# Four graph layers in one kernel: layer 0 scheduled in another order, dummy matmuls in five places, maxima by halving

**Profile.** How to read it: one execution, slowest core, us unless ns; L and a number is a source line. 1 busy time by engine, 2 the same in 40 slices (tenths; PEclk the granted TensorE clock), 3 DMA queues, 4 the chain that set the end, 5 groups by cost and what they waited for, 6 DMA issues and landing times.

```text
span 906.0 us, 10401 instructions
## 1 busy us (share of the span) xinstructions
PE 441.6 (49%) x3650; PEld 375.3 (41%) x3660; DVE 498.1 (55%) x1718; ACT 243.0 (27%) x374; POOL 567.6 (63%) x648
## 2 busy tenths in 40 slices
PE   1556585988696827062617022221224204741947
PEld 0113153767686826062617021221223204741937
DVE  5455686989784663757584424242424404168174
ACT  4757666644122310101010102020202005152420
POOL 4303767627775037777777477777773777777771
PEclk9879688999798868566768655655555757875969
DMA  8999999943224012323232222222221222223231
GB/s 357 427 405 424 405 406 403 401 166 74 53 49 70 25 44 53 76 54 78 54 76 54 55 53 53 77 64 65 76 52 48 53 53 54 54 55 78 54 74 38
DMA packets 36504, 117.96 MB, mean 130 GB/s; under 512 B 10456, under 2 KB 22496, under 8 KB 32096
## 3 DMA queue, kind: packets, MB, share of 16 engines
q1 hardware_dynamic: 17696, 79.29, 22.1%
q0 software_dynamic: 18176, 37.76, 18.4%
q10 hardware_dynamic: 576, 0.20, 0.1%
HBM read 106.61 MB, written 10.60 MB: 129 GB/s over the span
## 4 chain that ended last, share of the span: by engine, by line
POOL 46%; issue 17%; PE 15%; DMA 12%; DVE 6%; ACT 3%; ACTq 0%; POOLq 0%; SPq 0%; DVEq 0%
POOL big L661 26%; POOL work L661 20%; DMA work<-in_adj_dram 10%; PE bank L1003 3%; PE bank L967 3%; PE bank L1107 2%; ACT work L747 2%; PE bank L1033 2%; PE bank L1130 2%; PE bank L886 2%; DMA work<-table,index 1%; DMA work<-table,pack_index 1%; DVE moments L1504 1%; DVE work L1573 0%; PE bank L1087 0%
## 5 line engine op out<-in xcount | busy, mean ns | idle before, releaser
L661 POOL DMA_INDIRECT big<-table,index x305 | 296.9, 974 | 180.4 <-issue 91.4
L661 POOL DMA_INDIRECT work<-table,index x239 | 229.4, 960 | 72.8 <-issue 72.8
L747 ACT ACTIVATE work<-work 128x4096 bf16<-128x4096 uint32 x32 | 115.7, 3616 | 55.2 <-DMA work<-in_adj_dram 45.9
L732 ACT ACTIVATE deviation<-variance 128x6 f32<-128x6 f32 (+2 forms) x30 | 6.1, 203 | 364.9 <-DVE variance L1509 364.8
L886 PE MATMUL bank<-work,fold_w 128*128 128x512 bf16 x246 | 75.1, 459 | 1.0 <-issue 0.7
L1067 PE MATMUL bank<-ranked,sel_mem 128*128 128x128 f32 x512 | 60.3, 282 | 10.7 <-DVE sel_mem L1563 10.7
L1067 PEld LDWEIGHTS bank<-ranked,sel_mem 128*128 128x128 f32 x512 | 60.0, 199 | 11.2 <-DVE sel_mem L1563 11.2
L1573 DVE TENSOR_REDUCE big<-big 128x128 f32<-128x256 f32 (+5 forms) x28 | 31.1, 1111 | 53.5 <-DMA big<-table,index 52.9
L1054 PE MATMUL bank<-big,to_row 128*128 128x128 f32 x96 | 19.2, 388 | 81.5 <-DMA big<-table,index 81.5
L1573 DVE TENSOR_REDUCE work<-work 128x128 f32<-128x256 f32 (+5 forms) x28 | 31.1, 1112 | 46.6 <-DMA work<-table,index 46.1
L1054 PEld LDWEIGHTS bank<-big,to_row 128*128 128x128 f32 x96 | 18.3, 297 | 82.1 <-DMA big<-table,index 48.3
(11 more groups left out here) (265 smaller groups left out, 1028.3 us busy)
## 6 DMA issues: line engine op xcount, KB each, us to landing
work<-in_adj_dram SPq DMA_DIRECT2D x32, 2048.0 KB, 14.1
big<-table,index POOLq DMA_INDIRECT x305, 2.6
work<-table,index POOLq DMA_INDIRECT x239, 2.6
table<-record SPq DMA_DIRECT2D x1, 2112.0 KB, 16.8
table<-ranked SPq DMA_DIRECT2D x8, 258.0 KB, 4.8
sel_mem<-in_x_dram SPq DMA_DIRECT2D x1, 2048.0 KB, 9.3
table<-work SPq DMA_DIRECT2D x4, 390.0 KB, 2.5
table<-record SPq DMA_DIRECT2D x4, 384.0 KB, 2.9
```

The costliest lines, as they stand in the source:

```text
L661: pool.indirect_dma_start(out=got[:, slot, :], out_offset=None, in_=table, in_offset=bass.IndirectOffsetOnAxis(ap=ap, axis=0)).then_inc(la ...
L747: nc.scalar.activation(mask_buf[t % 2], adj_buf[t % 3].bitcast(U32), ACT.Copy, accum_out=row_sum[:, t:t + 1]).then_inc(masked, 1)
```

**Timings so far.**

| | before |
|---|---|
| median of 3 runs | 907.6 us |
| the profiled execution's own time | 907.75 us |
| its span in the profile | 906.0 us |
| TensorE busy | 441.6 us (49%) |
| VectorE busy | 498.1 us (55%) |
| ScalarE busy | 243.0 us (27%) |
| GpSimd busy | 567.6 us (63%) |
| chain that ended last: GpSimd, issue, TensorE, DMA | 46%, 17%, 15%, 12% |
| mean granted TensorE clock | 0.735 of full speed |

**Reference program.**

```python
x = _layernorm(x + _L0_gnn_ref(adj, x, L0_gnn_attn), axis=-1)   # softmax over neighbours of leaky_relu(s_i + s_j), times x
x = _layernorm(x + _L1_gnn_ref(x, adj), axis=-1)                # maximum of the neighbours' rows, 0 without neighbours
x = _layernorm(x + _L2_gnn_ref(x, adj), axis=-1)                # the same
x = _layernorm(x + _L3_gnn_ref(x, adj, L3_gnn_W, L3_gnn_a), axis=-1)  # h = x @ W; softmax over neighbours, times h
```

**Change tried.**

- The three lists are in another order. Group 0's `index`, `split`, `nat` and `norm` come after earlier tiles; `back_a0` and `back_b0` stand after tile 23, ahead of `places2` (before: after tiles 26 and 27, behind `places2` and `permute2`).
- `places(0)` waits for `wa_copied` in place of the count of GpSimd's constants; the copy of `wa` stands after tile 6.
- A new function `stay_busy` multiplies constants into a PSUM bank that nobody reads, 512 columns a time. It stands in five places, each in the last group of a layer: ahead of the unpacking of group 3's scores in layer 0 (30 matmuls, after the wait for the last search), behind the sums of group 3 in layer 0 (8), in layer 2 between `unpack` and the wait for the normalised rows (30, after the wait for that group's gathers into `gathered_a`), and in layer 3 ahead of (5, after a wait for group 2's normalised rows) and behind (9) the unpacking of group 3's scores.
- In layers 1 and 2 `merge` takes the maximum over the gathered rows by halving with `tensor_tensor`, in place of one `tensor_reduce` over a strided view.
- In layer 3, `add_totals` waits for the sums behind the first instruction, which doesn't need them.

```diff
--- before.py
+++ after.py
@@ -121,19 +121,19 @@
 STEPS = {0: 15, 1: 7, 2: 7, 3: 16}
 
 
-DVE_AFTER = {7: ["half_decode0", "rest_decode0", "classes0"], 8: ["rank0"], 9: ["index0"], 13: ["pack0", "lone_a0", "join_rows0"], 
-             14: ["lone_b0"], 15: ["decode1"], 16: ["classes1", "rank1", "turn0"], 17: ["lone_d0", "index1"], 18: ["lone_a1"], 
-             19: ["lone_b1"], 20: ["score0"], 22: ["weigh0"], 23: ["pack1", "decode2", "classes2", "rank2", "split0"], 24: ["splitb0"], 
-             25: ["index2"], 26: ["lone_d1", "lone_a2", "lone_b2", "pack2"], 27: ["half_decode3", "score1", "nat0"], 28: ["turn1"], 
-             29: ["weigh1"], 31: ["norm0", "rest_decode3", "split1", "classes3", "rank3", "splitb1", "index3", "lone_d2", "lone_a3", "score2",
-                  "lone_b3", "weigh2", "pack3", "turn2", "split2", "nat1", "splitb2", "norm1", "lone_d3", "score3", "weigh3", "late_score3", "turn3",
-                  "late_weigh3", "split3", "nat2", "splitb3", "late_split3", "norm2", "late_splitb3", "norm3"]}
-PE_AFTER = {9: ["places0"], 10: ["permute0"], 11: ["packs0"], 13: ["lone_a0"], 16: ["places1"], 17: ["lone_c0", "permute1"], 19: ["packs1", "lone_a1"], 
-            21: ["score0"], 23: ["weigh0"], 25: ["places2", "lone_c1", "permute2"], 26: ["back_a0", "lone_a2"], 27: ["packs2", "back_b0", "score1"], 
-            31: ["weigh1", "lone_c2", "places3", "permute3", "back_a1", "score2", "packs3", "lone_a3", "back_b1", "weigh2", "lone_c3", "back_a2",
-                 "score3", "back_b2", "weigh3", "late_weigh3", "back_a3", "back_b3", "late_back3"]}
-ACT_AFTER = {17: ["lone_b0"], 22: ["score0"], 25: ["lone_b1"], 27: ["split0", "lone_b2"], 29: ["score1"], 31: ["norm0", "split1", "score2",
-                  "lone_b3", "split2", "norm1", "score3", "late_score3", "split3", "late_split3", "norm2", "norm3"]}
+DVE_AFTER = {5: ["half_decode0"], 6: ["join_rows0"], 7: ["rest_decode0", "classes0", "rank0"], 8: ["index0"], 9: ["lone_a0", "lone_b0"], 
+             11: ["pack0"], 13: ["turn0"], 15: ["decode1", "lone_d0", "classes1"], 16: ["rank1"], 17: ["index1", "score0"], 18: ["lone_a1", "pack1"], 
+             19: ["lone_b1", "weigh0"], 21: ["split0"], 22: ["splitb0"], 23: ["decode2", "classes2", "nat0", "norm0", "rank2"], 
+             25: ["index2", "lone_a2", "lone_d1"], 27: ["lone_b2", "pack2"], 28: ["score1"], 29: ["turn1", "weigh1"], 31: ["half_decode3",
+                  "rest_decode3", "split1", "classes3", "rank3", "splitb1", "index3", "lone_d2", "lone_a3", "score2", "lone_b3", "weigh2", "nat1",
+                  "norm1", "turn2", "split2", "pack3", "splitb2", "turn3", "lone_d3", "score3", "weigh3", "nat2", "late_score3", "late_weigh3",
+                  "split3", "splitb3", "late_split3", "norm2", "late_splitb3", "norm3"]}
+PE_AFTER = {7: ["places0", "permute0"], 8: ["packs0"], 10: ["lone_a0"], 15: ["lone_c0"], 16: ["places1"], 17: ["permute1"], 18: ["packs1", "score0"], 
+            19: ["lone_a1"], 21: ["weigh0"], 23: ["back_a0", "back_b0"], 24: ["places2", "lone_c1"], 25: ["permute2"], 27: ["lone_a2"], 
+            28: ["packs2"], 29: ["score1"], 31: ["weigh1", "lone_c2", "places3", "permute3", "back_a1", "score2", "lone_a3", "packs3", "back_b1",
+                  "weigh2", "lone_c3", "back_a2", "score3", "back_b2", "weigh3", "late_weigh3", "back_a3", "back_b3", "late_back3"]}
+ACT_AFTER = {13: ["lone_b0"], 20: ["score0"], 22: ["lone_b1"], 23: ["split0"], 25: ["norm0"], 29: ["lone_b2"], 30: ["score1"], 
+             31: ["split1", "score2", "lone_b3", "norm1", "split2", "score3", "late_score3", "split3", "late_split3", "norm2", "norm3"]}
 
 
 def steps_after(order, t):
@@ -757,7 +757,7 @@
                 if t == 5:
                     act.wait_ge(w_turned, 1)
                     nc.scalar.copy(w_t[:, :], ps_wt).then_inc(wt_copied, 1)
-                if t == 7:
+                if t == 6:
                     act.wait_ge(wa_made, 1)
                     nc.scalar.copy(w_aug[:, F:F + 1], ps_wa[:, 1:2])
                     nc.scalar.copy(w_aug[:, F + 1:F + 2], ps_wa[:, 0:1]).then_inc(wa_copied, 1)
@@ -889,7 +889,7 @@
 
             def places(g):
                 if g == 0:
-                    pe.wait_ge(pool_made, POOL_MADE)
+                    pe.wait_ge(wa_copied, 1)
                 pe.wait_ge(classes_made, g + 1)
 
                 def tiles(back):
@@ -900,6 +900,11 @@
                     mm(ps_place, ones_bf[:, :], tiles(back), start=False, stop=False)
                 mm(ps_place, ones_bf[:, :], below_count[:, 0:CLASSES].unsqueeze(2).to_broadcast([P, CLASSES, GT]), start=False, stop=True)
                 mm(ps_count, ones_bf[:, :], below_count[:, :], start=True, stop=True).then_inc(placed, 1)
+
+            def stay_busy(bank, count):
+
+                for _ in range(count):
+                    mm(bank[:, :], first_row[:, :], iota16[:, 0:FOLDED], start=True, stop=True)
 
             def permute(g):
                 pe.wait_ge(sel_made, g + 1)
@@ -1033,9 +1038,14 @@
                             last = mm(ps_lone, lone_w[:, s, :], record[:, s, 0:C_ONE + 1], start=(s == 0), stop=(s == T - 1))
                         last.then_inc(lone_summed, 1)
                     elif step == "score":
+                        if g == G - 1:
+                            pe.wait_ge(searched, T)
+                            stay_busy(banks[1], 30)
                         unpack_dst(0, g)
                     elif step == "weigh":
                         sums(g, W0)
+                        if g == G - 1:
+                            stay_busy(banks[1], 8)
                     elif step == "late_weigh":
                         sums(G, W0)
                     elif step in ("back_a", "back_b"):
@@ -1072,6 +1082,9 @@
                 pe.wait_ge(own_read, G * HALVES)
                 for g in range(G):
                     unpack(2, g)
+                    if g == G - 1:
+                        pe.wait_ge(gathered_a[g], a_landed(2))
+                        stay_busy(banks[7], 30)
                     for j, (lo, hi) in enumerate(((CUT, GT), (0, CUT))):
                         if j == 0:
                             pe.wait_ge(normed_act, act_norms(2, g))
@@ -1111,7 +1124,12 @@
 
                 pe.wait_ge(unpack_free, 2 * G)
                 for g in range(G):
+                    if g == G - 1:
+                        pe.wait_ge(normed_act, act_norms(3, G - 2))
+                        stay_busy(banks[7], 5)
                     unpack_dst(3, g)
+                    if g == G - 1:
+                        stay_busy(banks[7], 9)
                     if g == 2:
                         bring_home(1, range(HALVES), 0, GT)
                     sums(G + 1 + g, W3)
@@ -1482,9 +1500,9 @@
 
                 _, g, lo, hi = BATCHES[b]
                 y = rows_of[3]
-                dve.wait_ge(totals_ready, b + 1)
                 if lo == 0:
                     do(V.scalar_tensor_tensor(y[:, g * GT, 0:F], h_mean[:, :], no_nbr[:, g:g + 1], own_of[3][:, g * GT, 0:F], ALU.mult, ALU.add)); after()
+                dve.wait_ge(totals_ready, b + 1)
                 for c, n in ((0, 1), (1, 1), (2, 2), (4, 4)):
                     if lo <= c < hi:
                         at = slice(g * GT + c, g * GT + c + n)
@@ -1570,7 +1588,12 @@
 
                 def merge(first, end):
                     rows = slots(got, first, end)[:, :, :, 0:F]
-                    return V.tensor_reduce(totals(got, first, end), rows.rearrange("p c k f -> p c f k"), AX.X, ALU.max)
+                    left = DEPTH[first]
+                    while left > 2:
+                        pairs = left // 2
+                        do(V.tensor_tensor(rows[:, :, 0:pairs, :], rows[:, :, 0:pairs, :], rows[:, :, left - pairs:left, :], ALU.max)); after()
+                        left -= pairs
+                    return V.tensor_tensor(totals(got, first, end), rows[:, :, 0, :], rows[:, :, 1, :], ALU.max)
 
                 def merge_spill(i):
                     k = SPILL[i][0]
```

**Forecast.** Layer 0 was taken as bound by the matrix load, then from 195 us by GpSimd's gathers. Gathers 18, dummy matmuls 3 + 2 + 2 and halving 1 summed to 26 us, from 907.6 to 882 us, range 870 to 896.

**Outcome.** The kernel now needs 1.5% less time.

The kernel after takes 892.6 us (891.57 to 894.23, 4 runs) against 907.4 us (904.99 to 907.61, 4 runs) of before on the same chip: ratio 0.9845, 95% interval 0.9822 to 0.9867, so 12 to 16 us faster. The profiled execution took 893.05 us, its span is 891.3 us (before 906.0 us).

A forecast was written before the change was run, and what follows sets the result against it.

The forecast's parts named there:

- 18 for the gathers: Layer 0: of 20 us by which group 2's gathers begin earlier, 18 reach layer 1's start, allowing for new VectorE waits.
- The wait for group 0's turning back: Layer 0: GpSimd's 17.9 us idle ahead of group 2's first gather goes, as the turning back moves ahead of group 2's places.
- Group 2 would begin near 175 us: Layer 0: group 2's gathers begin 20 us earlier, as their indices, permuted by 179.4 us before, come earlier too.
- The whole 20 us should pass on to layer 1's start, as three layers follow in series: Layer 0: group 2's earlier gathers bring layer 1's start forward by the same 20 us, taken as 18.
- The last tile 8 us earlier: Layer 0's load: with less queued behind tile 25, the last tile comes some 8 us earlier, enough for group 3's lists.
- The end of layer 0: Layer 0's end, where it hangs on TensorE: dummy matmuls raise the clock and give 2 us.
- a way to the other side: Load of layer 0: normalisation delays casts and folds, dummies block real matmuls, 912 us; chance of slower 0.06.
- The dummies in layers 2 and 3: Ends of layers 2 and 3: dummy matmuls raise TensorE's clock, returning 2 us in layer 2 and 3 in layer 3.
- Halving: Maximum over gathered rows, layers 1 and 2: halving reads fewer elements and saves perhaps 0.5 us in each.

**Why the prediction was right and where it failed.**

**Direction and range.** 892.6 us was measured, 882 forecast with 870 to 896 as the range, and faster with a chance of 0.9. The gain is 15 us where 26 were summed, and nearly the whole difference lies in layer 0: 10.5 us came where 20 were written down (18 for the gathers, 2 for dummy matmuls).

**The main cause of the outcome** is the new order of layer 0, and the dummy matmuls come second. Where the kernel before got the new order and nothing else, it took 897.6 us (ratio 0.9914, 0.9879 to 0.9949), and layer 1 began at 319.4 us, as in the kernel after (319.3), against 329.8 before. Where the kernel after got the old order back, and kept the dummies, the halving and the moved wait, it took 896.3 us (ratio 0.9881, 0.9836 to 0.9927), and layer 1 began at 325.5. So the order by itself gives all of the 10.5 us in layer 0. The parts overlap: without the new order, the dummies would have got 4.4 of these, and the timed medians (8.9 us off for the order alone, 10.2 for the rest alone, with overlapping intervals) can't rank them. The 4.6 us of layers 2 and 3 belong to the dummies, the halving and the moved wait.

**The wait for group 0's turning back: right, and gone.** GpSimd's 17.9 us idle time ahead of group 2 ended with that step's move into the load.

**Group 2 would begin near 175 us: wrong by 9 us.** It began at 184.3, after 9.68 us of waiting for its own indices. I had said that these would come earlier than before, when their permutation ended at 179.4. They came later: the places and lone sums followed a turning back of 10.88 us on TensorE, and VectorE normalised group 0 (5.4 us) ahead of group 2's ranks, so that the selection matrix was ready at 179.35 us. With both moved behind the indices, group 2 began at 179.6.

**"The whole 20 us should pass on to layer 1's start, as three layers follow in series": the step that failed most.** It took gathers for the one thing that layer 0 hangs on, and left out that group 3's gathers need indices from the last tile. VectorE's row that writes group 3's indices, in the kernel before and then in the kernel after:

```profile
237.90 0.19 DVE L1306 TENSOR_SCALAR index<-scratch 128x56 int32<-128x56 f32 x1
```

```profile
235.96 0.19 DVE L1324 TENSOR_SCALAR index<-scratch 128x56 int32<-128x56 f32 x1
```

Before, they were written at 238.1 us and GpSimd came to them at 242.5; 0.3 us passes from the writing to the gather (236.15 to 236.42 in the kernel after). So only 4.2 us of the 17.9 were there to be had behind group 2. The rest of the 6.1 us gained at group 3's start is the 1.9 us by which the indices themselves came earlier. In six traces, of five kernels with the new order or nearly so, group 2 starts between 179.6 and 184.8 us, and layer 1 followed group 3's start at 81.7 to 82.9 us, and never group 2's. With group 2's indices ahead of group 0's normalisation and of group 1's lone sums, group 2 began 5 us earlier and the kernel ended 5 us later (898.4 us against 893.6 on the same chip).

**The last tile 8 us earlier: mis-sized.** It was requested at 188.9 us in place of 195.9, 7 us earlier, but it was cast at 202.1 in place of 205.4, 3.3 us earlier. The request came 7 us sooner into a full queue. Before, the DMA engines had stood idle ahead of it (share 0.02 from 187 to 195.3 us), and the tile was there at most 9.5 us after its request. Now they were busy with the tiles ahead of it (share 0.93 from 181 to 188.9 us, 1.01 from there to the landing), and it took 13.2 us. From the cast to the indices it took 32.7 us before and 34.1 after, through group 1's sums on TensorE, which VectorE waits for before it searches the last tiles.

**The end of layer 0: 2 us forecast for the dummies, and they gave none.** Layer 0 did gain 4.4 us behind group 3's start (87.3 us from there to layer 1 before, 82.9 after), and these are the order's too. With the order alone it was 82.0 us: the last turning back took 9.55 us in place of 11.43, the wait ahead of the last 14 sums, in which the old order made a selection matrix, was 1.6 us shorter, and these sums were 0.7 us shorter. Without the dummies layer 1 began at 318.5 us, with them at 319.3 and 320.4. They delayed the unpacking of scores by 2.0 us and gave 1.5 back. Only in the old order were they worth 4.4 us (325.5 against 329.8). That they might stand in front of real matmuls was in the prediction, as a way to the other side.

**The range held partly by luck.** By the way that was forecast, through the gathers, 6.1 us came of 18. The 4.4 us at the end of layer 0 came from an effect of the order that the prediction did not have. Without them the time would be 897 us (an estimate, 892.6 + 4.4), just outside the range.

**The dummies in layers 2 and 3: right, and smaller.** Forecast were 2 and 3 us. Taking them out cost 1.0 to 1.5 us in layer 2 and 1.2 to 1.9 in layer 3, by one trace without them against two of the kernel after. All five traces with dummies lie below the one without, in both layers (at most 185.9 against 186.9 us, and 205.2 against 206.3). The clock followed: in the last 12.2 us of layer 2 it was 1.00 with dummies and 0.58 without, and the same 12 matmuls took 1.61 us and 2.97. Of the array's clock the Trainium skill says that it is 1.2 or 2.4 GHz by how busy the array has been recently (TensorE: Matmul & The Clock Gate, What's actually happening); by that rule, the traces agree: in layer 3 the first 26 matmuls of group 3's sums took 5.82 us before, where those of group 2 took 2.90, and 5.64 with the order alone, 4.71 in the kernel after without the dummies, and 3.17 with them. What made the 4.71 out of 5.64 was not taken apart.

**Halving: right in size for layer 2, nothing in layer 1, and the reason was wrong.** Forecast was 0.5 us in each, as halving reads fewer elements. It reads more: for 256 outputs, each over four rows, it reads 1536 elements in place of 1024. What it saves is the slow rate at which the one reduction ran (the last section). Layer 2 without dummies is 186.9 us, 1.2 shorter than the 188.1 of before; of that the maxima behind the last big landing save 0.8 us (2.97 before, 2.13 after), and they are on the chain. Layer 1 kept its 181.2 to 181.7 us in all eight traces. There the chain runs through GpSimd's gathers to the last small landing (506.5 us before, 496.65 after), and only the maxima behind that one count: 1.69 us before, 1.41 after, so 0.3 us was there to be had. The gathers ahead of it took 0.7 us longer (173.5 us from layer 1's start to the last one before, 174.2 after), which is more than that; why they did is open.

**What to carry to other kernels.**

A wait on the chain is worth no more than the slack of the next thing that the same queue needs: before summing a removed wait, look when the inputs of the following stages are ready (here the last group's indices, 4.2 us ahead of their use). Work moved into a load that looks idle enough can delay the load's own last piece; follow that piece to its consumer. A transfer that is requested earlier, but behind others, lands earlier by less (here 3.3 us for 7). The dummy matmuls paid where TensorE stood idle ahead of a burst that the chain ran through (1.0 to 1.9 us in layers 2 and 3). In layer 0 the last of them ended 2 us after the real work was ready, in an order that kept the clock up without them, and nothing was gained.

**What the runs showed of the hardware.**

VectorE's `tensor_reduce` ran at two rates, by how it read its input. Over 4096 elements, contiguous along the reduced axis (x times the attention vector), it took 4.42 us, 1.08 ns an element, as `tensor_tensor` over 4096 did (4.43 us). The maxima over gathered rows read with a stride of a whole row. Over two chunks of four rows they took 1.91 us for 1024 elements, 1.87 ns each, but over two and three rows, with the same stride, 0.42 us for 256 and 0.59 for 384. From two views of the kernel before, first the instructions on one tile (min/median/max in ns), then the groups by shape (busy us, mean ns):

```profile
L1212 DVE TENSOR_REDUCE record<-sel_mem x2: 4421/4421/4421, 14.8 to 23.7; 128x32 f32<-128x4096 f32 x2
```

```profile
L1573 DVE TENSOR_REDUCE work<-work 128x256 f32<-128x1024 f32 x4 | 7.6, 1911 | 15.4 <-DMA work<-table,index 15.4
...
L1573 DVE TENSOR_REDUCE work<-work 128x128 f32<-128x256 f32 x8 | 3.4, 425 | 0.3
...
L1573 DVE TENSOR_REDUCE work<-work 128x128 f32<-128x384 f32 x4 | 2.4, 594 | 0.1
...
L1619 DVE TENSOR_REDUCE joined_rows<-to_row 128x128 f32<-128x1024 f32 x1 | 1.9, 1924 | 0.0
```

The last row is a sum over eight rows with such a stride, into half as many outputs, and takes the same 1.9 us. So neither the operation (maximum or sum) nor the number of outputs makes the difference. What is left in these rows is the stride together with how many rows are reduced: over two and three it was fast, over four to eight slow (640 elements over five rows took 1.24 us). Why is open.

And the groups by shape of the kernel after:

```profile
L1594 DVE TENSOR_TENSOR work<-work 128x512 f32<-128x512 f32 x4 | 2.8, 688 | 14.1 <-DMA work<-table,index 14.1
...
L1596 DVE TENSOR_TENSOR work<-work 128x256 f32<-128x256 f32 x4 | 1.7, 424 | 0.1
```

The same maximum over four rows by halving takes 0.69 and 0.42 us, 1.11 in place of 1.91. By these two rows `tensor_tensor` costs 1.03 ns more for each element; one reduction over 1024 at that rate would take 1.22 us (an estimate), so 0.7 of the 0.8 us saved are the slow rate avoided. The Trainium skill calls `tensor_reduce` the slowest operation of this engine and advises to consider restructuring it on a hot path (VectorE: DVE Perf Modes, Rules for kernel authors). The traces agree for the strided reads over four rows and more; over contiguous elements it cost no more an element than `tensor_tensor`.
